# Index scores summed over heads by TensorE instead of VectorE

## What was changed

In the setup, four matrices `head_w` are made (identity times one head's weight), and the masks are cast to bf16. TensorE sums the heads in a bank with them, 4 fp32 products and one bf16 product for the mask, behind the third pick of the tile before. VectorE's sum is gone; its first top-8 round reads the bank and stands in the phase of the fourth pick, where it stood behind the picked scores. The picked scores wait for this round, as they use the same bank. ScalarE's next relu waits for TensorE's sum. `dl` now lies in `Y1`.

```diff
+        topmask_bf = sb("topmask_bf", [P, 192], BF16)
+        head_w = sb("head_w", [P, NIH, P])
...
+                    def index_sum(t):
+                        Wt, k = index_width(t), 1 if t == 0 else 0
+                        lo = 0 if t == 0 else Wt - P
+                        pe.wait_ge(ix_relu.sem, ix_relu.at(b, 4 * t + 4))
+                        for h in range(NIH):
+                            mm(bank[k][:, 0:Wt], head_w[:, h, :], relu_s[:, h, 0:Wt], start=(h == 0), stop=False,
+                               skip_group_check=True)
+                        mm(bank[k][:, lo:Wt], ident_bf[:, :], topmask_bf[:, 0:64] if t == 0 else topmask_bf[:, 64:192],
+                           start=False, stop=True, skip_group_check=True).then_inc(ix_sum.sem, ix_sum.up())
+
                     if i == 0:
                         pe.wait_ge(kt_sb.sem, kt_sb.at(b, 1))
                         for h in range(NIH):
                             index_scores(0, h, h)
+                        index_sum(0)
...
+                        if c == 2 and i < NT - 1:
+                            index_sum(i + 1)
                         yield
...
                     if i < NT - 1:
-                        pe.wait_ge(ix_relu.sem, ix_relu.at(b, 4 * i + 8))
+                        pe.wait_ge(ix_used.sem, ix_used.at(b, i + 2))
...
                         if t >= 1:
-                            act.wait_ge(ix_used.sem, ix_used.at(b, 4 * t + h - 3))
+                            act.wait_ge(ix_sum.sem, ix_sum.at(b, t))
...
-                def index_sum(t):
-                    Wt = index_width(t)
-                    dve.wait_ge(ix_relu.sem, ix_relu.at(b, 4 * t + 1))
-                    TS(score[:, 0, 0:Wt], relu_s[:, 0, 0:Wt], w("idxw")[:, 0:1], None, ALU.mult).then_inc(ix_used.sem, ix_used.up())
-                    dve.wait_ge(ix_used.sem, ix_used.now(b))
-                    for h in range(1, NIH):
-                        dve.wait_ge(ix_relu.sem, ix_relu.at(b, 4 * t + h + 1))
-                        STT(out=score[:, 0, 0:Wt], in0=relu_s[:, h, 0:Wt], scalar=w("idxw")[:, h:h + 1],
-                                 in1=score[:, 0, 0:Wt], op0=ALU.mult, op1=ALU.add).then_inc(ix_used.sem, ix_used.up())
-                        dve.wait_ge(ix_used.sem, ix_used.now(b))
-                    lo = 0 if t == 0 else Wt - P
-                    mask = co("top0") if t == 0 else co("top1")
-                    TT(score[:, 0, lo:Wt], score[:, 0, lo:Wt], mask, ALU.add).then_inc(vec.sem, vec.up())
-                    dve.wait_ge(vec.sem, vec.now(b))
...
                     cur, nxt = score[:, r % 2, 0:Wt], score[:, (r + 1) % 2, 0:Wt]
+                    if r == 0:
+                        cur = bank[1 if t == 0 else 0][:, 0:Wt]
+                        dve.wait_ge(ix_sum.sem, ix_sum.at(b, t + 1))
...
                         if c >= 1:
                             turned(c - 1)
+                        if c == 3 and i < NT - 1:
+                            top8(i + 1, 0)
                         yield
 
                     turned(3)
-                    if i < NT - 1:
-                        index_sum(i + 1)
                     yield
...
                     TT(SRd[:, :, :], sp_, RO[:, :, 32:33].to_broadcast([P, 8, 32]), ALU.subtract).then_inc(sr_d.sem, sr_d.up())
-                    if i < NT - 1:
-                        top8(i + 1, 0)
...
+            CP(topmask_bf[:, 0:64], once("top0"))
+            CP(topmask_bf[:, 64:192], once("top1"))
+            for h in range(NIH):
+                TS(head_w[:, h, :], ident, w("idxw")[:, h:h + 1], None, ALU.mult)
```

More of the change, by code:

```diff
@@ L130, in build @@
         trig = sb("trig", [P, 2, 9, HALF])
-        dl = sb("dl", [P, 8, HALF])
         Aneg = sb("Aneg", [P, 2, DS])
@@ L192, in build @@
         Y1 = sb("Y1", [P, NT, D])
+        dl = Y1[:, :, :].rearrange("p n d -> p (n d)")[:, 18 * HALF:26 * HALF].rearrange("p (a c) -> p a c", a=8)
         stats = sb("stats", [P, NT, 6])
@@ L278, in build @@
         ix_relu = signal("index_relu_ready", 4 * NT)
-        ix_used = signal("index_relu_used", 4 * NT)
+        ix_sum = signal("index_sum_in_psum", NT)
+        ix_used = signal("index_sum_used", NT)
         q_ps = signal("q_in_psum", NT)
@@ L1369, in top8 @@
                         m = dve.match_replace(nxt, top[:, 8 * r:8 * r + 8], cur, NEG_TOP)
-                    m.then_inc(vec.sem, vec.up())
-                    dve.wait_ge(vec.sem, vec.now(b))
+                    done = ix_used if r == 0 else vec
+                    m.then_inc(done.sem, done.up())
+                    dve.wait_ge(done.sem, done.now(b))
                 for i in range(NT):
@@ L1377, in tiles @@
                     if i == 0:
-                        index_sum(0)
                         top8(0, 0)
@@ L1814, in build @@
             assert s.k == s.per, f"{name} rises {s.k} times in a batch row, not {s.per}"
-PER = {"vec": 85, "vec2": 70, "vec_k": 6, "act": 8, "act2": 33, "act_k": 2}
+PER = {"vec": 77, "vec2": 70, "vec_k": 6, "act": 8, "act2": 33, "act_k": 2}
 SET_SIN = 5
@@ L1898 @@
     every = constants()
-    first = ("tri", "lmask", "cosb", "sinb")
+    first = ("tri", "lmask", "cosb", "sinb", "top0", "top1")
     consts, atc = pack({k: v for k, v in every.items() if k not in first}, P)
```

## The computation

```
s_i = relu(einsum('bthd,bsd->bths', q_i, k_i))      # 4 index heads of 64
I = einsum('bths,h->bts', s_i, idx_w)
I = where(local, inf, I); I = where(causal, -inf, I) # local: the last 64 keys
_, idx = top_k(I, 96)
```

## Where the time went without the edit

| | |
|---|---|
| time, median of 3 | 1586.19 us (1582.75 to 1589.22) |
| profiled execution | 1590.3 us, span 1588.5 us |
| PE, PEld busy | 925.1 us (58%), 549.7 us (35%) |
| DVE busy | 1044.2 us (66%) |
| ACT busy | 558.0 us (35%) |
| mean granted TensorE clock | 0.749 |
| chain that ended last | DVE 36%, PE 22%, issue 14%, ACT 7% |

### Profiler output for the unedited kernel

One profiled execution on the slowest core, in us unless ns is written; L12 is line 12 of the kernel. 1 busy time (PEld: TensorE's weight loads), 2 busy tenths in 40 slices (PEclk: granted clock), 3 DMA queues, 4 the chain that ended last, 5 costly groups with the idle time before them and its releaser, 6 DMA issues.

```text
span 1588.5 us, 31008 instructions
## 1 busy us (share of the span) xinstructions
PE 925.1 (58%) x11808; PEld 549.7 (35%) x11808; DVE 1044.2 (66%) x2345; ACT 558.0 (35%) x1242; POOL 44.1 (3%) x40
## 2 busy tenths in 40 slices
PE   3665563766366664577447576476636575462654
PEld 2443452434134352344224253344323253230122
DVE  4445634467689864466689974565779975335995
ACT  2343332546252222455433231355433231234320
POOL 0000000110000000010000000010000000010000
PEclk8656785789577796688667798688759888675686
DMA  3111000310323200301222300211033210201420
GB/s 127 28 35 35 23 17 13 81 36 2 89 67 72 57 2 23 81 5 32 63 67 74 81 2 8 56 33 36 14 90 90 65 28 8 60 1 54 99 60 7
DMA packets 84840, 72.38 MB, mean 46 GB/s; under 512 B 24528, under 2 KB 63440, under 8 KB 84496
## 3 DMA queue, kind: packets, MB, share of 16 engines
q1 hardware_dynamic: 84688, 70.34, 17.6%
HBM read 66.51 MB, written 3.80 MB: 44 GB/s over the span
## 4 chain that ended last, share of the span: by engine, by line
DVE 36%; PE 22%; issue 14%; ACT 7%; DMA 2%; SPq 2%; DVEq 1%; POOL 0%; ACTq 0%; POOLq 0%
DVE SG L1659 6%; DVE CV L1669 2%; PE bank L810 2%; DVE XP L1669 2%; PE bank L526 2%; PE bank L697 2%; PE bank L729 2%; PE bank L855 2%; DVE Y L1746 2%; DVE big L1650 2%; SPq L461 2%; PE bank L813 1%; DVE ml L1399 1%; DVE big L1638 1%; PE bank L845 1%
## 5 line engine op out<-in xcount | busy, mean ns | idle before, releaser
L697 PE MATMUL bank<-onehot,tparts 128*32 128x256 bf16 x3840 | 136.1, 304 | 46.8 <-DVE onehot L1438 46.6
L1659 DVE TENSOR_TENSOR_SCAN SG<-big 128x512 f32<-128x512 f32 x128 | 149.2, 1207 | 14.5 <-ACT big L1158 9.2
L697 PEld LDWEIGHTS bank<-onehot,tparts 128*32 128x32 bf16 x3840 | 109.6, 107 | 81.0 <-DVE onehot L1438 42.4
L855 PE MATMUL bank<-XP,CO 128*128 128x512 f32 x128 | 83.0, 782 | 60.2 <-DVE XP L1669 60.2
L855 PE MATMUL bank<-CV,CO 128*128 128x512 f32 x128 | 87.5, 822 | 44.4 <-DVE CV L1669 44.4
L1158 ACT ACTIVATE big<-DEL,Aneg 128x512 f32<-128x512 f32 x128 | 84.6, 714 | 55.3 <-DVE SG L1659 44.0
L990 ACT ACTIVATE relu_s<-bank,nml 128x192 f32<-128x192 f32 (+1 forms) x128 | 53.0, 426 | 133.6 <-DVE nml L1404 133.6
L1399 DVE TENSOR_REDUCE ml<-bank 128x2 f32<-128x384 f32 (+1 forms) x64 | 33.8, 569 | 90.9 <-PE bank L629 45.6
L1438 DVE TENSOR_SCALAR onehot<-ib,CO 128x1024 bf16<-128x1024 f16 x160 | 72.6, 493 | 23.1 <-PE bank L697 15.8
L729 PE MATMUL bank<-GT,QBD 128*32 128x32 f32 x3072 | 58.6, 210 | 44.1 <-DVE G L1447 34.0
L526 PE MATMUL bank<-CO,relu_s 128*128 128x128 f32 (+2 forms) x256 | 43.0, 324 | 65.6 <-ACT relu_s L990 65.6
(11 more groups left out here) (302 smaller groups left out, 1928.0 us busy)
## 6 DMA issues: line engine op xcount, KB each, us to landing
BC<-bc_rows SPq DMA_DIRECT2D x128, 256.0 KB, 4.4
ib<-idx_rows SPq DMA_DIRECT2D x64, 256.0 KB, 4.2
big<-comb_rows SPq DMA_DIRECT2D x8, 1024.0 KB, 10.0
rows_bounce<-RO SPq DMA_DIRECT2D x256, 8.5 KB
W<-w SPq DMA_DIRECT2D x1, 2818.0 KB, 13.7
RB<-rows_bounce SPq DMA_DIRECT2D x16, 136.0 KB, 2.1
X<-x SPq DMA_DIRECT2D x4, 256.0 KB, 2.8
out<-CV SPq DMA_DIRECT2D x4, 256.0 KB, 2.3
```

The source lines that it names most:

```text
L697: m = mm(bank[2 + c % 2][32 * bb:32 * bb + 32, 256 * kind:256 * kind + 256], tparts[:, kt, part, 32 * kind:32 * kind + 32], onehot[:, n % ...
L855: mm(bank[5 + j][:, :], ident, hC[(n - 1) % 2][:, j, :], start=(n == 1), stop=(n == DS)).then_inc(ysum.sem, ysum.up())
L1659: m = dve.tensor_tensor_scan(hs[:, j, :], dA[:, n % 2, j, :], dBu[:, n % 2, j, :], 0.0, ALU.mult, ALU.add)
```

## Forecast, written ahead of the run

VectorE was taken to bound rows beside the rest; in the first row the chain alternates between TensorE, ScalarE and VectorE. Terms: -8.5 + 4 + 1.5 - 1 = -4 us, so 1582 us, range 1571 to 1592.

## On the chip

The kernel now needs 0.87% more time.

The changed kernel took 1602.24 us (median of 4 runs, 1598.02 to 1604.52), the kernel before 1587.7 us (median of 4): ratio 1.0087, 95% interval 1.0053 to 1.0121. It is slower by about 14.5 us (0.9%), where 4 us less had been forecast. The time lies outside the range.

What follows compares the result with a forecast made beforehand.

Steps and rivals of the forecast that it cites:

- Tile 0 would start each row earlier, 1 us off in all: Start of each batch row: the sum of tile 0 starts the row a little earlier, 1 us off in all.
- The 448-column tiles beside the scans give 8.5 us: Widest tiles in three batch rows: VectorE's sum leaves the chain of waits, 2.83 us each, 8.5 us off.
- Row 0 loses 4 us: First row, which runs alone: TensorE's sum ahead of the fourth pick costs 1.3 us on each of three tiles.
- Moving the top-8 round is neutral in the rows with other work beside them: Rows other than the first: moving the first top-8 round ahead of the last turned chunk is about neutral.
- The setup costs 1.5 us: Setup: four scalings at 0.29 us and two small copies add 1.5 us.
- The strongest way to a slower kernel: Six narrow transitions beside the rest lose about 2 us each, half of 8.5 us shows: 1598 us; over 0.5% slower 0.20.
- The rival that TensorE simply has too much work: Tiles 1 to 3, follow-up forecast: four fp32 products cost wherever they stand, 1588 us or more; no chance given.

## Review

### Why the prediction was wrong

The main cause of the loss is the sum of tile 0. At the start of each batch row TensorE makes the query products as soon as the first relu has freed its bank, and what VectorE waits for next hangs on TensorE's order from there: in row 0 on the query products themselves, in rows 1 to 3 on the router's products of the work woven beside (`rest`), which come behind them. The change puts five products ahead of all these, which also wait for all four relus: in row 2 the query products began 0.28 us after the first relu and now begin 2.58 us after it. With tile 0's sum back on VectorE and all else changed the kernel took 1591.1 us against 1602.2 us, and with tile 0's sum alone on TensorE it took 1603.7 us against 1587.6 us before. The four row starts, read in the two profiles, are 8.3 us longer, of 15.2 us in all; row 0's three other tiles add 7.2 us, the narrower tiles beside the rest 6.7 us and the time to the first table pass 1.8 us, and the 448-column tiles beside the scans take 8.75 us off.

Point by point:

- **Tile 0 would start each row earlier, 1 us off in all.** This is the step that failed, in sign and size: +8.3 us. It gave no price for TensorE's new products there and didn't ask what they stood in front of. VectorE's 1.6 us were in the shade of the query products; TensorE's 2.2 us are in series with them. They were also long for their size: the granted clock was 0.50 (1.2 GHz) at all four row starts, with TensorE idle for 0.42, 3.47, 5.54 and 4.52 us directly before. The Trainium skill says in "TensorE: Matmul & The Clock Gate", Part 1 (The HAM clock gate), that a gate lets fewer of the 2.4 GHz pulses through according to how busy TensorE has been of late; the trace agrees, with 0.50 at this sum and 1.00 at the one in the middle of the picks.
- **The 448-column tiles beside the scans give 8.5 us.** This held: 3.16, 3.11 and 2.48 us, 8.75 us, with the moved round inside the same stretches.
- **Row 0 loses 4 us,** 1.3 us in each of three tiles, as TensorE's sum stands ahead of the fourth pick. Too small: 2.69 + 1.74 + 2.78 = 7.2 us. The fourth turned chunk of the widest tile came 3.21 us later relative to the third (5.26 us against 2.05 us), where 1.3 us had been put. Before, TensorE made the last three picks there back to back (216 products from 163.38 to 169.71), so its sum of 3.27 us counts almost whole.
- **Moving the top-8 round is neutral in the rows with other work beside them.** Wrong for the 320-column tiles: +2.73, +2.98 and +1.24 us, 7.0 us (those of 192 columns: +1.18, +1.28 and -2.70 us). Two queues meet in front of the fourth turned chunk, TensorE's sum with the picks behind it and VectorE's round, and the later one counts. With one head product instead of four in tiles 1 to 3 the kernel still took 1601.4 us, and with the round back in its old place, and the sum left, 1607.7 us. In row 0 the round's old place had been free: from the shifted scores to TensorE's products with the picked values it was 3.49 us with the round between them (176.64 to 180.13) and 3.49 us without it (186.71 to 190.20).
- **The setup costs 1.5 us.** The first table pass came 1.8 us later, so the size is near, but by luck. The six new passes took 1.28 us and stood where VectorE had waited 1.15 us for TensorE: from the first weights' arrival to the last setup pass (`rank_turn`) it is 6.1 us with them and without. The 1.8 us are 1.16 us by which VectorE's first pass on the weights from DRAM came later (11.70 us against 10.54 us) and 0.6 us behind the setup. In the other kernels with the same six passes the first table pass came 0.1 to 2.1 us later.
- **The strongest way to a slower kernel** was 2 us in each of the six narrow tiles beside the rest, with only half of the 8.5 us gained. The narrow tiles lost 6.7 us, not 12 us, almost all in those of 320 columns; the 8.5 us came whole; and the larger loss, at the row starts, wasn't in it. That the forecast for this case (1598 us) lies near the measured 1602 us is not to its credit.

The rival that TensorE simply has too much work falls: with the same head products for tiles 1 to 3 issued behind the fourth pick, the round in its old place and tile 0 on VectorE, the kernel took 1580.9 us, 0.42% less than before (interval 0.18% to 0.67%). Against the kernel with tile 0 on VectorE but sum and round ahead of the fourth chunk (1591.1 us) the places of the sum and the round are worth 10 us.

What stays open: with tile 0's sum alone on TensorE the loss was 16 us, of which the row starts and the later first table pass show 9 us. The spread of single executions (1583 to 1597 us for the kernel before) is of the size of the loss itself, so medians are compared, and the profiles differ in stretches that no edit touched: the end of the program, behind the last SR pass (the first pass of a tile that reads the query products), took 323.6 to 330.5 us in the eight profiles. Why the kernel with the round back and the sum ahead of the pick was slower than the changed one by 5 us isn't settled either, nor why the run with one head product gains in row 0 and loses as much elsewhere.

### What to carry to other kernels

Work that is moved from one engine to another must be priced by what it stands in front of in the new engine's program, not by its busy time: the same head products for tiles 1 to 3 cost or gave depending on whether a product that others waited for came behind them (1591.1 us or 1580.9 us, with tile 0 on VectorE in both). Look first for the short pieces that start a stage, where the new engine may be slow (a granted clock of 0.50 here) and its next instruction is the head of the chain. And when an edit puts two things ahead of the same instruction, taking one away shows only what it stood out above the other; take both.

### What the runs showed of the hardware

Two things had not been expected. At all four row starts eight fp32 passes of 64 columns took 1.97 us at a granted clock of 0.50, while in row 0 eight of 192 columns took 1.57 us and eight of 448 columns 3.27 us at 1.00, and eight of 320 columns 2.42 us at 1.00 in row 2: at the lower clock the narrowest sum cost more than one three times as wide at the higher. And the top-8 search costs almost the same from the bank as from SBUF: in the changed kernel MAX8 over 448 columns took 0.59 to 0.63 us from the bank and 0.62 to 0.63 us from `score`, over 192 columns 0.33 to 0.37 us and 0.35 to 0.36 us.

TensorE's streams of 192 small products (the picked scores) also showed stops that wait for nothing that the profile shows, at other places in each kernel: nine of 0.3 to 1.9 us in the kernel before, four of 0.8 to 1.1 us in the changed one, eleven of 0.3 to 2.8 us in the one with only tile 0's sum on TensorE. What causes them is open. In row 0's picked scores for the 448-column tile, the kernel before had one (1.38 us) and the changed kernel none:

```profile
175.25 0.84 PE L729 MATMUL bank<-GT,QBD 128*32 128x32 f32 x40 [1.38 <-issue]
```

Where nothing else is in the way, this alone moves a stretch by a microsecond or more without any change in the work, so a difference of that size in one profile isn't evidence.
